# Graph attention merges: self loops per head on small views, one reciprocal per node in tc1 and tc2

**Trace summary.** How to read it: one execution, slowest core, us unless ns; L and a number is a source line. 1 busy time by engine, 2 the same in 40 slices (tenths; PEclk the granted TensorE clock), 3 DMA queues, 4 the chain that set the end, 5 groups by cost and what they waited for, 6 DMA issues and landing times. The chain is left out here.

```text
span 6295.2 us, 96272 instructions
## 1 busy us (share of the span) xinstructions
PE 4495.7 (71%) x20660; PEld 2925.5 (46%) x20660; DVE 4915.9 (78%) x8350; ACT 2747.7 (44%) x4598; POOL 4175.7 (66%) x4380
## 2 busy tenths in 40 slices
PE   2677777647777763688888758888884777777497
PEld 1455555325555542345455434544543455555265
DVE  5788888658888885699999859999993999999601
ACT  1577777637777773233333323333331333333200
POOL 3777777557777773677777577777774777777400
PEclk9778888768888895798998869899995888888699
DMA  6666666446666661577777557777772777777576
GB/s 227 147 170 167 172 173 168 125 91 167 168 173 167 171 171 55 134 188 180 186 185 179 154 119 182 182 186 184 185 177 48 198 196 200 196 198 197 139 260 214
DMA packets 1543470, 1066.91 MB, mean 169 GB/s; under 512 B 746802, under 2 KB 1360184, under 8 KB 1543344
## 3 DMA queue, kind: packets, MB, share of 16 engines
q1 hardware_dynamic: 1061660, 592.99, 34.5%
q0 software_dynamic: 140192, 282.81, 20.0%
q10 hardware_dynamic: 341492, 189.66, 10.2%
HBM read 686.65 MB, written 463.12 MB: 183 GB/s over the span
## 5 line engine op out<-in xcount | busy, mean ns | idle before, releaser
L572 POOL DMA_INDIRECT rows<-table,ix x4080 | 3885.7, 952 | 1250.1 <-issue 1216.4
L598 PEld LDWEIGHTS ps<-cst,rows 128*128 128x128 f32 x4896 | 755.4, 227 | 495.2 <-issue 495.2
L833 ACT ACTIVATE rows<-ps 128x512 f32<-128x512 f32 x1020 | 607.2, 595 | 851.3 <-PE ps L650 820.0
L816 ACT ACTIVATE arg<-dl 128x512 f32<-128x512 f32 x510 | 319.4, 626 | 1472.6 <-DVE dl L764 1423.7
L722 DVE TENSOR_TENSOR_SCAN ex<-fl,ex,ps 128x512 f32<-128x512 bf16 x510 | 647.7, 1270 | 387.4 <-PE ps L607 386.7
L598 PE MATMUL ps<-cst,rows 128*128 128x128 f32 x4896 | 834.1, 322 | 0.0
L757 DVE TENSOR_TENSOR_SCAN Nx<-ps,Nx,fl 128x512 f32<-128x512 f32 x510 | 648.4, 1271 | 0.0
L797 DVE TENSOR_TENSOR_SCAN num<-ps,num,pv 128x512 f32<-128x512 f32 x510 | 647.7, 1270 | 0.0
L791 DVE TENSOR_TENSOR_SCAN den<-ps,den,wt 128x512 f32<-128x512 f32 x510 | 639.4, 1254 | 0.0
L596 PE MATMUL ps<-cst,rows 128*128 128x128 f32 x1632 | 317.5, 354 | 428.7 <-DMA rows<-table,ix 427.0
L650 PE MATMUL ps<-cst,num 128*128 128x128 f32 x2040 | 558.6, 289 | 0.0
(11 more groups left out here) (266 smaller groups left out, 7758.4 us busy)
## 6 DMA issues: line engine op xcount, KB each, us to landing
ends<-rows ACTq DMA_DIRECT2D x612, 256.0 KB
fl<-flags SPq DMA_DIRECT2D x1020, 128.0 KB
xd<-spread SPq DMA_DIRECT2D x1020, 128.0 KB
counts<-M SPq DMA_DIRECT2D x610, 200.0 KB
ends<-rows SPq DMA_DIRECT2D x408, 256.0 KB
rows<-table,ix POOLq DMA_INDIRECT x4080
TT<-counts SPq DMA_DIRECT2D x12, 3200.0 KB, 11.0
rows<-counts SPq DMA_DIRECT2D x12, 3200.0 KB, 11.2
```

The costliest lines, as they stand in the source:

```text
L572: pool.indirect_dma_start(out=Gt[s][:, j, h, :], out_offset=None, in_=table[:, :], in_offset=on_axis0(ix[s][:, k:k + 1])) \
L598: last = pe.matmul(cols, rows, ident, start=False, stop=(j == J - 1))
L833: act.activation(O[s][:, :, 2 * k:2 * k + 2, :], pN[:, :].rearrange("p (j c f) -> p c j f", j=2, c=2), ACT.Copy) \
```

**Timings so far.**

| what | before |
|---|---|
| median of 3 runs | 6283.54 us (6283.33 to 6292.15) |
| profiled execution: time, span | 6297.02 us, 6295.2 us |
| busy share of the span: PE, PEld, DVE, ACT, POOL | 71%, 46%, 78%, 44%, 66% |
| PE busy, mean granted clock | 4495.7 us, 0.837 |
| gat1, part 2: VectorE ahead of the exponentials | 1293.59 to 1299.06 us |
| gat1, part 2: the two exponentials | from 1302.51 us, 1.15 us |
| gat1, part 2: VectorE behind them, up to the merged sum | 1303.69 to 1311.59 us |
| VectorE work at the end of tc2, part 1's divide (L1072 to L1074) | 4787.93 to 4792.73 us |

**Computes.**

```python
def _gat_conv(x, src, dst, num_nodes, W, a_s, a_d, heads, out_ch):   # 4 heads, then 1; self loops added
    h = (x @ W).reshape(-1, heads, out_ch)
    alpha_s = (h * a_s[None]).sum(-1)
    alpha_d = (h * a_d[None]).sum(-1)
    e = alpha_s[src] + alpha_d[dst]
    e = jnp.where(e > 0, e, NEG_SLOPE * e)
    m = jax.ops.segment_max(e, dst, num_segments=num_nodes)
    w = jnp.exp(e - m[dst])
    denom = jax.ops.segment_sum(w, dst, num_segments=num_nodes)
    alpha = w / (denom[dst] + 1e-16)
    return jax.ops.segment_sum(alpha[:, :, None] * h[src], dst, num_segments=num_nodes)

def _transformer_conv(x, src, dst, edge_attr, ...):                  # run twice, one score per edge
    ...
    alpha = a / denom[dst]
    msg = alpha[:, None] * (v[src] + e)
    out = jax.ops.segment_sum(msg, dst, num_segments=n_nodes)
    return out + x @ ws + bs
```

**Patch.** In `add_self_loops` the logits, maxima, exponentials and denominators, which are equal for all features of a head, are computed once for each head (four in gat1, one in gat2) and spread by broadcast only in the products with the 64 features; one exponential on ScalarE covers both arguments. In `divide`, tc1 and tc2 take one reciprocal for each node and broadcast it; pt keeps its 64.

```diff
-        def divide(c, dve, q, out):
+        def divide(c, dve, kind, q, out):
 
             r = tiles(q)
+            if kind in ("tc1", "tc2"):
+                share = st1[0][:, r]
+                c(dve.reciprocal(share, R[:, r, 64]))
+                c(dve.tensor_tensor(share, share, has[:, r], ALU.mult))
+                c(dve.tensor_tensor(out, R[:, r, 0:64], bc(share), ALU.mult))
+                return
             c(dve.reciprocal(out, R[:, r, 64:128]))
             c(dve.tensor_tensor(out, out, R[:, r, 0:64], ALU.mult))
             c(dve.tensor_tensor(out, out, bc(has[:, r]), ALU.mult))
...
+        def head_count(kind):
+            return 4 if kind == "gat1" else 1
+
         def add_self_loops(c, dve, kind, q):
...
+            r, nt, nh = tiles(q), PARTS[q][1], head_count(kind)
+            part = tmp[1][:, r, :]
+            own_arg, run_arg, top, total = (part[:, :, nh * i:nh * i + nh] for i in range(4))
+            packed = R[:, r, 64:128].rearrange("p t (h f) -> p t h f", h=nh)
+            own = TT[0:NP, r, 0:128].rearrange("p t (h f k) -> p t h f k", h=nh, k=2)
+            target = TT[0:NP, r, 128:192].rearrange("p t (h f) -> p t h f", h=nh)
...
+            c(dve.tensor_tensor(own_arg, own[:, :, :, 0, 0], target[:, :, :, 0], ALU.add))
+            c(dve.scalar_tensor_tensor(own_arg, own_arg, 0.2, own_arg, ALU.mult, ALU.max))
+
+            c(dve.tensor_tensor(run_arg, packed[:, :, :, 1], per_head(has[:, r]), ALU.mult))
             c(dve.tensor_scalar(st1[0][:, r], has[:, r], -1.0, BIG, ALU.add, ALU.mult))
...
+            c(dve.tensor_tensor(run_arg, run_arg, per_head(st1[0][:, r]), ALU.add))
+            c(dve.tensor_tensor(top, run_arg, own_arg, ALU.max))
+            c(dve.tensor_tensor(own_arg, own_arg, top, ALU.subtract))
+            c(dve.tensor_tensor(run_arg, run_arg, top, ALU.subtract))
             dve.sem_inc(sem("loop_args"), 1)
-            dve.wait_ge(sem("loop_exps"), 2 * part_count(kind, q))
...
+            dve.wait_ge(sem("loop_exps"), part_count(kind, q))
+
+            c(dve.tensor_tensor(total, packed[:, :, :, 0], run_arg, ALU.mult))
+            c(dve.scalar_tensor_tensor(total, total, 1e-16, own_arg, ALU.add, ALU.add))
+            c(dve.reciprocal(total, total))
+            c(dve.tensor_tensor(run_arg, run_arg, total, ALU.mult))
+            c(dve.tensor_tensor(own_arg, own_arg, total, ALU.mult))
+
+            c(dve.tensor_tensor(by_head(h), by_head(R[:, r, 0:64]), per_row(run_arg), ALU.mult))
+            c(dve.tensor_tensor(by_head(s0), own[:, :, :, :, 1], per_row(own_arg), ALU.mult))
+            c(dve.tensor_tensor(h, h, s0, ALU.add))
...
             if kind.startswith("gat"):
                 act.wait_ge(sem("loop_args"), part_count(kind, q))
-                for t in (tmp[0], SK):
-                    act.activation(t[:, r, :], t[:, r, :], ACT.Exp).then_inc(sem("loop_exps"), 1)
+                args = tmp[1][:, r, 0:2 * head_count(kind)]
+                act.activation(args, args, ACT.Exp).then_inc(sem("loop_exps"), 1)
```

More of the change, by code:

```diff
@@ new lines, in add_self_loops @@
+            packed = R[:, r, 64:128].rearrange("p t (h f) -> p t h f", h=nh)
+            own = TT[0:NP, r, 0:128].rearrange("p t (h f k) -> p t h f k", h=nh, k=2)
+            target = TT[0:NP, r, 128:192].rearrange("p t (h f) -> p t h f", h=nh)
+            per_head = lambda t: t.unsqueeze(2).to_broadcast([NP, nt, nh])
+            per_row = lambda t: t.unsqueeze(3).to_broadcast([NP, nt, nh, 64 // nh])
+            by_head = lambda t: t.rearrange("p t (h f) -> p t h f", h=nh)
+            h, s0 = H[:, r, :], tmp[0][:, r, :]
@@ L1090, in add_self_loops @@
+            c(dve.tensor_tensor(own_arg, own[:, :, :, 0, 0], target[:, :, :, 0], ALU.add))
+            c(dve.scalar_tensor_tensor(own_arg, own_arg, 0.2, own_arg, ALU.mult, ALU.max))
+            c(dve.tensor_tensor(run_arg, packed[:, :, :, 1], per_head(has[:, r]), ALU.mult))
             c(dve.tensor_scalar(st1[0][:, r], has[:, r], -1.0, BIG, ALU.add, ALU.mult))
-            c(dve.tensor_tensor(sk, sk, bc(st1[0][:, r]), ALU.add))
-            c(dve.tensor_tensor(top, sk, s0, ALU.max))
-            c(dve.tensor_tensor(s0, s0, top, ALU.subtract))
@@ L1094, in add_self_loops @@
-            c(dve.tensor_tensor(sk, sk, top, ALU.subtract))
+            c(dve.tensor_tensor(run_arg, run_arg, per_head(st1[0][:, r]), ALU.add))
+            c(dve.tensor_tensor(top, run_arg, own_arg, ALU.max))
+            c(dve.tensor_tensor(own_arg, own_arg, top, ALU.subtract))
+            c(dve.tensor_tensor(run_arg, run_arg, top, ALU.subtract))
             dve.sem_inc(sem("loop_args"), 1)
-            dve.wait_ge(sem("loop_exps"), 2 * part_count(kind, q))
-            for k in range(2):
-                c(dve.tensor_tensor(pairs(h)[:, :, :, k], packed[:, :, :, 0], pairs(sk)[:, :, :, k], ALU.mult))
@@ L1137, in post_dve @@
             elif kind in ("tc1", "tc2"):
-                divide(c, dve, q, h)
+                divide(c, dve, kind, q, h)
                 c(dve.tensor_tensor(h, h, TT[0:NP, r, 192:256], ALU.add))
```

**Forecast.** Between edge passes, engines hand parts to each other, so time counts only where a part's chain waits for VectorE. 42 (gat1, gat2) + 1 (tc1) + 4 (tc2) = 47 us less: 6237 us, range 6224 to 6256.

**After the run.** Change in run time: -0.71%.

The changed kernel takes 6243.98 us (median of 4 runs, 6237.18 to 6253.99) against 6287.84 us (4 runs, 6283.33 to 6296.69) before: 43.9 us less, ratio 0.9929 with a 95% interval of 0.9915 to 0.9943.

A forecast was written before the change was run, and what follows sets the result against it.

The forecast's parts named there:

- tc1: End of tc1: GpSimd's gathers and scatters run back to back, scatters waiting only 1.5 us; a gain of 1 us.
- Small operations: VectorE in the gat1 and gat2 merges: 32 elements near 0.2 us, the small reciprocal near 0.35 us.
- Which part of a chain counts: gat1 and gat2: parts 1 and 2 gain only behind the exponentials, some 5.5 us each, part 0 about 10.3; both 42 us.
- tc2: End of tc2: parts 1 and 2 wait for TensorE, so only part 0's shorter divide counts, 4 us.
- The slower outcome: Passes after the shorter gaps get a lower TensorE clock: 1.5%, 67 us, ending near 6303 us; slower had chance 0.02.

**Why the prediction was right, with tc1 sized too low.**

**Main cause.** The gain is a shorter chain in the merges of gat1 and gat2, the stretches at the end of a pass in which the layer is finished. Most of it is VectorE's; on ScalarE one exponential (0.26 or 0.22 us) takes the place of two (1.15 to 1.25 us together), which is about 5.7 of the 42.6 us that the two merges lost. With only the self-loop merge changed, the kernel ran at 0.9935 of its time before (41 of 6286.92 us), and the two merges shrank from 63.1 to 42.2 us and from 83.6 to 61.9 us. With only the divides of tc1 and tc2 changed, it ran at 0.9988, and the merges of gat1 and gat2 were as long as before.

**Small operations.** The prediction put a 32-element operation near 0.2 us and its reciprocal near 0.35 us; they take 0.19 to 0.21 and 0.353 us (in gat2, with 8 elements, 0.17 to 0.18 and 0.21 us). The operations on a part's 512 elements took 0.69 us and their reciprocal 3.35 us. The Trainium skill, "VectorE: DVE Perf Modes", section "The TRN2 errata", gives (N+151)/0.96 ns for a float32 addition of N elements and calls it exact at 512 and 2048; that is 691 ns for 512 and, as an estimate, 191 ns for 32. The trace agrees: 192 ns for the plain 32-element operations and 692 ns for 512.

**Which part of a chain counts.** In gat1 and gat2 only what lies behind the exponentials was said to count in parts 1 and 2, about 5.5 us each, and part 0 with both sides, 10.3 us. Measured: 5.35 and 5.34 us in gat1, 5.6 and 5.6 us in gat2, part 0 10.2 and 10.5 us. The rest of the saved work turned into waiting: VectorE's waits for the exponentials of parts 1 and 2 grew from 5.65 and 4.63 us to 8.43 and 7.42 us in gat1, since ScalarE first writes the tables of the part before: in part 2 of gat1 VectorE was ready at 1278.66 us, and the exponential started at 1285.79 us, right behind the last table copy. Extra work shows it outright: seven additions in a row (5.1 to 5.6 us) at each of eight places ahead of waits, 39 us more of VectorE's time, left the kernel at 6239.2 us (6244.0 us without them; only tc1's stretch, with two of the places, grew, by 3.0 us), and the same additions at seven places behind the exponentials and in part 0 of tc2, 37 us more, made it 6275.3 us.

**tc2.** Only part 0's divide was said to count, 4 us, as parts 1 and 2 wait for TensorE. The merge lost 4.1 us; of part 1's divide, 3.7 us shorter, all went into the wait for TensorE, 7.29 us before and 10.95 us after.

**tc1, the term that was mis-sized.** 1 us was counted, without a working, as GpSimd's gathers and scatters run back to back. Up to the gather of one more row, the crossing row, with which GpSimd ends the stretch, it lost 2.7 us, and 2.8 us with the divides changed alone. What was missed is the wait ahead of that one gather, behind all scatters; the scatters' own wait of 1.5 us, which the prediction looked at, is five bare gaps of 0.3 us. GpSimd before, 3610 to 3690 us:

```profile
3680.05 0.97 POOL L904 DMA_INDIRECT spread<-TT,idx_first  x1 [0.30 <-issue]
3683.19 0.89 POOL L910 DMA_INDIRECT cross_row<-targets,idx_cross  x1 [2.17 <-DMA ix<-in_src_g]
```

GpSimd after, 3560 to 3640 us:

```profile
3626.80 0.97 POOL L904 DMA_INDIRECT spread<-TT,idx_first  x1 [0.30 <-issue]
3628.07 0.89 POOL L910 DMA_INDIRECT cross_row<-targets,idx_cross  x1 [0.30 <-issue]
```

By the code that gather waits for the writes of the targets (the profile names another DMA), and these follow the tables. ScalarE's last table copy of tc1 ended 11.2 us ahead of it before (at 3671.95 us) and 15.0 us ahead after (at 3613.04 us). The wait fell from 2.17 to 0.30 us, the bare gap between two of GpSimd's instructions: 1.87 us. It was 0.30 us too with the divides changed alone, and 2.19 us with the self-loop merge changed alone. Another 0.76 us came from the 25 gathers ahead, 32.00 us before and 31.24 us after: before, four of them took 0.98 to 1.23 us beside VectorE's work, after, all took 0.94 to 0.96 us.

**The sum.** 47 us were predicted (6237 us), the merges lost 49.4 us in the trace, and the medians differ by 43.9 us (6243.98 us), with an interval that holds both: 36 to 53 us. The slower outcome, a lower TensorE clock in the passes behind the shorter gaps, did not come: the granted clock was 0.837 of 2.4 GHz in the profiled execution before and 0.842 after. In the pass behind gat1's merge it was lower, 0.81 against 0.83, but that pass still took 1129.0 us against 1133.8, and its clock was 0.81 as well with the divides changed alone, where gat1's merge is as long as before. Behind tc2's merge, to the end, it was 0.83 against 0.84, and that stretch took 0.9 us longer.

**What to carry to other kernels.**

Where the engines of a stretch hand parts to each other, split each engine's work at its waits, and count a saving only where the next step waits for that engine; here 73.6 us less on VectorE were worth 43.9 us. A value that is equal along an axis should be computed once and broadcast at its last use, the reciprocal first of all. Where the instructions of one engine, back to back, set the time of a stretch, look at the wait ahead of the last of them too; here it held 1.87 of tc1's 2.7 us.

**What was not expected of the hardware.**

VectorE slows GpSimd's issue of gathers, and it depends on the operation that is running when the gather begins. In the kernel before, at the end of tc1, gathers took 0.94 us during the whole 3.75 us reciprocal of part 0 (3629.78 to 3633.53 us), and one that began in the middle of a multiplication behind it took 1.18 us. Timeline of GpSimd before, 3626 to 3650 us:

```profile
3632.26 0.94 POOL L896 DMA_INDIRECT R<-ends,idx_end  x1 [0.30 <-issue]
3633.51 0.94 POOL L896 DMA_INDIRECT R<-ends,idx_end  x1 [0.30 <-issue]
3634.76 1.18 POOL L896 DMA_INDIRECT R<-ends,idx_end  x1 [0.30 <-issue]
```

VectorE before, 3615 to 3720 us:

```profile
3629.78 3.75 DVE L1072 RECIPROCAL H<-R 125x576 f32<-125x576 f32 x1 [21.86 <-DMA R<-ends,idx_end]
3633.57 0.76 DVE L1073 TENSOR_TENSOR H<-H,R 125x576 f32<-125x576 f32 x1
3634.36 0.76 DVE L1074 TENSOR_TENSOR H<-H,has 125x576 f32<-125x576 f32 x1
3635.16 0.76 DVE L1139 TENSOR_TENSOR H<-H,TT 125x576 f32<-125x576 f32 x1
```

In the changed kernel with seven extra additions in a row put ahead of part 0's divide, it was 1.28 to 1.50 us a gather under them, against 0.94 us right before and behind. The delay follows what is left of the operation under way. The gather at 3634.76 us began 0.36 us before the end of its multiplication and took 0.24 us more; the first gather in the additions began 0.68 us before the end of the first of them (759 ns each) and took 0.56 us more. The gather at 3633.51 us began under the reciprocal and took 0.94 us, though two multiplications ran during it. So what VectorE costs GpSimd goes by the operation, not by busy time: in these rows almost all of it falls under operations with two inputs (one gather that began under the single-input operation behind them, L1140, took 0.98 us). Which of the two inputs' paths is shared was not tried here. The Trainium skill, "SBUF — State Buffer", section "Who interferes with whom", says that a VectorE instruction with two SBUF inputs contends with a GpSimd instruction that reads SBUF, and one with a single input outside the two-port modes does not. The trace agrees, with the 1.14 to 1.50 us of gathers under additions and the 0.94 us under the reciprocal.
